# Where the inverse deviation of 52 layer norms is computed, in an eight-core decoder stack

### Which function is being tuned?

```python
def _layernorm(x, g, b):
    m = jnp.mean(x, axis=-1, keepdims=True)
    v = jnp.mean((x - m) ** 2, axis=-1, keepdims=True)
    return (x - m) / jnp.sqrt(v + EPS) * g + b        # EPS 1e-5; 1e-12 in layer 1

x1 = _layernorm(x + mha(x, x, causal), ...)           # layers 0, 1
x2 = _layernorm(x1 + mha(x1, context), ...)
x3 = _layernorm(x2 + relu(x2 @ w1 + b1) @ w2, ...)
...
h = _ln(x); x = x + mha(h, h)                         # layers 2, 3
h = _ln(x); x = x + mha(h, context)                   # layer 3: _ln(context)
x = x + ffn(_ln(x))                                   # layer 3: experts
```

### What was edited?

`rstd` goes from ScalarE to POOL. ScalarE computed ln(var + eps) and exp(-0.5 y), and VectorE refined the result in three linked steps (r = r (1.5 - 0.5 (var + eps) r^2)). POOL now adds eps and raises to the power -0.5, in two linked operations on 128x2 elements, and VectorE normalises with that. A constant of two columns replaces the two eps columns, and the two tiles `log_var` and `newton` go. `rstd` no longer makes ScalarE load its table of exp after a gelu. The list is in a new order throughout, with the same steps but for `warm`, which has 86 matmuls in all in place of 221; the diff shows its first eight lines before and after.

```diff
--- before.py
+++ after.py
@@ -96,103 +96,102 @@
 ORDER = """
-input_turn:0 zero_rows:0 q:0.0 k:0.0 warm:3 lengths:0.0 v:0.0 zero_rows:1 input_turn:1 zero_rows:3
-input_turn:2 warm:6 v:0.1 q:0.1 zero_rows:2 k:0.1 scores:0.0 lengths:0.1 exp:0.0 k:0.2 exp:0.1 q:0.2
-scores:0.1 input_turn:3 shift:0.0 shift:0.1 scores:0.2 turn:0.0 shift:0.2 scores:0.3 lengths:0.2 turn:0.1
-shift:0.3 q:0.3 k:0.3 pv:0.0 pv:0.1 exp:0.2 scale:0.0 exp:0.3 scale:0.1 add:0.0 scores:0.4 rstd:0.0 add:0.1
-warm:8 lengths:0.3 norm:0.0 turn:0.2 shift:0.4 scale:0.2 turn:0.3 pv:0.2 pv:0.3 scores:0.5 scale:0.3 add:0.2
-shift:0.5 exp:0.4 turn:0.4 add:0.3 ctx_mask:0 scores:0.6 v:0.2 exp:0.5 norm_turn:0.0 warm:7 turn:0.5 exp:0.6
-shift:0.6 ctx_mask:1 v:0.3 scale:0.4 rstd:0.1 pv:0.4 scale:0.5 add:0.4 add:0.5 q:1.0 pv:0.5 ctx_turn:1.0 k:1.0
-turn:0.6 warm:9 lengths:1.0 scores:0.7 rstd:0.2 norm:0.1 pv:0.6 exp:0.7 scores:1.0 norm:0.2 shift:0.7
...
+input_turn:0 zero_rows:0 v:0.0 q:0.0 zero_rows:1 input_turn:1 k:0.0 warm:7 lengths:0.0 input_turn:3 q:0.1
+zero_rows:3 input_turn:2 v:0.1 k:0.1 q:0.2 lengths:0.1 zero_rows:2 shift:0.0 shift:0.1 scores:0.0 scores:0.1
+shift:0.2 exp:0.0 k:0.2 scores:0.2 exp:0.1 turn:0.0 scores:0.3 lengths:0.2 shift:0.3 turn:0.1 pv:0.0 pv:0.1
+scale:0.0 rstd:0.0 scale:0.1 q:0.3 add:0.0 k:0.3 add:0.1 scores:0.4 warm:8 lengths:0.3 v:0.2 shift:0.4
+norm:0.0 shift:0.5 exp:0.2 exp:0.3 scale:0.2 turn:0.2 scores:0.5 scale:0.3 add:0.2 add:0.3 turn:0.3
+norm_turn:0.0 pv:0.2 exp:0.4 ctx_mask:0 ctx_mask:1 scale:0.4 pv:0.3 rstd:0.1 turn:0.4 shift:0.6 exp:0.5
+norm:0.1 pv:0.4 scores:0.6 scale:0.5 turn:0.5 exp:0.6 ctx_turn:1.0 pv:0.5 q:1.0 scores:0.7 rstd:0.2 weights:2
+k:1.0 add:0.4 norm_turn:0.1 add:0.5 ctx_mask:2 ctx_mask:3 warm:16 lengths:1.0 v:0.3 v:1.0 turn:0.6 q:1.1
...
@@ -298,7 +297,7 @@
     at, n = {}, 0
     for name, width in (("ident", P), ("head_of_eight", HP), ("causal", T), ("iota", T), ("head_of_all", 32),
                         ("own_head", H), ("own_rows", SB),
-                        ("eps_small", 1), ("eps_large", 1), ("zero", 1),
+                        ("zero", 1), ("minus_half", 2),
                         ("cos", SW), ("sin", SW)):
         at[name] = (n, width)
         n += width
@@ -453,9 +452,7 @@
 
 
         stat = sb("stat", [P, 2 * NU, 2])
-        log_var = sb("log_var", [P, 2 * NU])
         rstd = sb("rstd", [P, 2 * NU])
-        newton = sb("newton", [P, 2 * NU])
 
         logits = sb("logits", [P, NU, NE])
         best = sb("best", [P, NU, NE])
@@ -508,7 +505,6 @@
 
         vector_step = sem("vector_step")
         pool_step = sem("pool_step")
-        scalar_step = sem("scalar_step")
         rstd_done = sem("rstd_done")
         ring = Ring([work[:, k, :] for k in range(4)], [sem(f"bank_filled{k}") for k in range(4)],
                     [sem(f"bank_read{k}") for k in range(4)])
@@ -913,14 +909,6 @@
 
             @block.scalar
             def _(act):
-                steps_done = [0]
-
-                def link(i):
-
-                    steps_done[0] += 1
-                    i.then_inc(scalar_step, 1)
-                    act.wait_ge(scalar_step, steps_done[0])
-
                 def mask_high_heads(a, s):
 
                     wait_k8_slot(act, a, s)
@@ -935,7 +923,7 @@
                 gelu_loaded = False
                 for step in steps:
                     kind = step[0]
-                    if kind in ("rstd", "ctx_rstd", "exp", "gate_exp") and gelu_loaded:
+                    if kind in ("exp", "gate_exp") and gelu_loaded:
                         act.preload_act_table_set("natural_log_exp_and_others")
                         gelu_loaded = False
                     if kind == "expert_up" or step[:2] == ("ffn_up", 2):
@@ -944,21 +932,7 @@
 
                         act.wait_ge(columns_in, 16)
                         columns_there = True
-                    if kind in ("rstd", "ctx_rstd"):
-                        if kind == "rstd":
-
-                            act.wait_ge(stats_done, STATS_N[step[1:]])
-                            units, eps = slice(2 * step[2], 2 * step[2] + 2), NORMS[step[1]]["eps"]
-                        else:
-                            s = step[1]
-
-                            act.wait_ge(ctx_stats, s + 1)
-                            units, eps = slice(NU + 2 * s, NU + 2 * s + 2), CTX_NORM["eps"]
-                        link(nc.scalar.activation(log_var[:, units], stat[:, units, 1], ACT.Ln,
-                                                  bias=K("eps_small" if eps == EPS_SMALL else "eps_large")))
-                        nc.scalar.activation(rstd[:, units], log_var[:, units], ACT.Exp, scale=-0.5)\
-                            .then_inc(rstd_done, 1)
-                    elif kind in ("input_turn", "norm_turn", "ctx_turn"):
+                    if kind in ("input_turn", "norm_turn", "ctx_turn"):
                         s = step[-1]
                         bank = ring.wait_filled(act, step)
                         cols = slice(s * SW, (s + 1) * SW)
@@ -1112,15 +1086,6 @@
                         stats_sent[done.name] = stats_sent.get(done.name, 0) + 1
                         last_stats.append((done, stats_sent[done.name]))
                         i.then_inc(done, 1)
-
-                def refine(units, eps, n):
-
-
-                    dve.wait_ge(rstd_done, n)
-                    r1, t1 = rstd[:, units], newton[:, units]
-                    link(nc.vector.scalar_tensor_tensor(t1, stat[:, units, 1], eps, r1, ALU.add, ALU.mult))
-                    link(nc.vector.scalar_tensor_tensor(t1, t1, -0.5, r1, ALU.mult, ALU.mult))
-                    link(nc.vector.scalar_tensor_tensor(t1, t1, 1.5, r1, ALU.add, ALU.mult))
 
                 def heads(ap, k=T):
                     return ap.rearrange("p (h k) -> p h k", k=k)
@@ -1338,10 +1303,10 @@
                     elif kind == "norm":
                         r, s = step[1:]
                         src = res if r == LN_ONLY else raw
-                        refine(slice(2 * s, 2 * s + 2), NORMS[r]["eps"], RSTD_N[("rstd", r, s)])
+                        dve.wait_ge(rstd_done, RSTD_N[("rstd", r, s)])
                         for u in (2 * s, 2 * s + 1):
                             i = nc.vector.tensor_scalar(normed[:, u, :], src[:, u, :], stat[:, u, 0:1],
-                                                        newton[:, u:u + 1], ALU.subtract, ALU.mult)
+                                                        rstd[:, u:u + 1], ALU.subtract, ALU.mult)
                         i.then_inc(normed_done, 1)
                         dve.wait_ge(normed_done, NORM_N[(r, s)])
                     elif kind == "ctx_mask":
@@ -1362,10 +1327,10 @@
                             statistics(c_tok, u, ctx_stats if u % 2 else None, NU)
                     elif kind == "ctx_norm":
                         s = step[1]
-                        refine(slice(NU + 2 * s, NU + 2 * s + 2), CTX_NORM["eps"], RSTD_N[("ctx_rstd", s)])
+                        dve.wait_ge(rstd_done, RSTD_N[("ctx_rstd", s)])
                         for u in (2 * s, 2 * s + 1):
                             i = nc.vector.tensor_scalar(c_normed[:, u, :], c_tok[:, u, :], stat[:, NU + u, 0:1],
-                                                        newton[:, NU + u:NU + u + 1], ALU.subtract, ALU.mult)
+                                                        rstd[:, NU + u:NU + u + 1], ALU.subtract, ALU.mult)
                         i.then_inc(ctx_normed, 1)
                         dve.wait_ge(ctx_normed, s + 1)
                     elif kind == "pick":
@@ -1426,6 +1391,12 @@
                     i.then_inc(pool_step, 1)
                     pool.wait_ge(pool_step, steps_done[0])
 
+                def inverse_deviation(units, eps):
+
+                    link(nc.gpsimd.tensor_scalar(rstd[:, units], stat[:, units, 1], eps, None, ALU.add))
+                    nc.gpsimd.tensor_tensor(rstd[:, units], rstd[:, units], K("minus_half"), ALU.pow)\
+                        .then_inc(rstd_done, 1)
+
                 pool.wait_ge(const_in, 16)
                 for step in steps:
                     kind = step[0]
@@ -1441,6 +1412,18 @@
                             K("own_head").rearrange("p (h o) -> p h o", o=1).to_broadcast([P, H, T]),
                             late[:].rearrange("p (o k) -> p o k", o=1).to_broadcast([P, H, T]), ALU.mult)\
                             .then_inc(len_masked, 1)
+                    elif kind == "rstd":
+                        r, s = step[1:]
+                        units = slice(2 * s, 2 * s + 2)
+
+                        pool.wait_ge(stats_done, STATS_N[(r, s)])
+                        inverse_deviation(units, NORMS[r]["eps"])
+                    elif kind == "ctx_rstd":
+                        s = step[1]
+                        units = slice(NU + 2 * s, NU + 2 * s + 2)
+
+                        pool.wait_ge(ctx_stats, s + 1)
+                        inverse_deviation(units, CTX_NORM["eps"])
```

(77 more changed lines are left out.)

56 lines of the change are left out of this document (42 added, 14 removed).

### Where does the old version spend its time?

One profiled execution on the slowest core, in us unless ns is written; L12 is line 12 of the kernel. 1 busy time (PEld: TensorE's weight loads), 2 busy tenths in 40 slices (PEclk: granted clock), 3 DMA queues, 4 the chain that ended last, 5 costly groups with the idle time before them and its releaser, 6 DMA issues.

```text
span 680.3 us, 18407 instructions; the slowest of 8 cores (676.2 to 680.3 us)
## 1 busy us (share of the span) xinstructions
PE 629.7 (93%) x7381; PEld 484.9 (71%) x7381; DVE 526.8 (77%) x1283; ACT 388.5 (57%) x802; POOL 135.4 (20%) x140
## 2 busy tenths in 40 slices
...
## 3 DMA queue, kind: packets, MB, share of 16 engines
...
...
## 4 chain that ended last, share of the span: by engine, by line
PE 57%; DVE 27%; issue 8%; ACT 6%; DMA 1%; POOL 0%; SPq 0%; DVEq 0%; ACTq 0%
PE work L909 8%; PE work L679 8%; PE work L898 7%; DVE top L1252 5%; PE work L791 5%; PE work L852 4%; PE work L701 4%; DVE probs L1256 3%; PE work L688 3%; PE work L822 3%; PE work L808 2%; DVE normed L1343 2%; PE sc L769 2%; PE sc L737 2%; DVE stat L1107 2%
## 5 line engine op out<-in xcount | busy, mean ns | idle before, releaser
L1010 ACT ACTIVATE probs<-probs 128x1024 f32<-128x1024 f32 x64 | 66.9, 1053 | 50.3 <-DVE probs L1256 50.2
L1019 ACT ACTIVATE pT<-work 128x512 f32<-128x512 f32 x128 | 69.2, 595 | 45.3 <-PE work L791 44.9
L1062 ACT ACTIVATE hid_late<-work,col 128x256 f32<-128x256 f32 x144 | 59.6, 475 | 39.4 <-PE work L898 38.7
L1256 DVE TENSOR_TENSOR probs<-sc,top 128x1024 f32<-128x1024 f32 x64 | 78.4, 1224 | 2.8 <-PE work L791 0.7
L1252 DVE TENSOR_REDUCE top<-sc 128x16 f32<-128x1024 f32 x64 | 77.9, 1218 | 1.9 <-PE sc L769 0.6
L791 PE MATMUL work<-const,probs 128*128 128x128 f32 x512 | 70.7, 285 | 8.3 <-ACT probs L1010 5.6
L1414 DVE SCALAR_TENSOR_TENSOR raw<-work,gates,raw 128x128 f32<-128x128 f32 x64 | 22.5, 351 | 69.1 <-PE work L909 68.8
L791 PEld LDWEIGHTS work<-const,probs 128*128 128x128 f32 x512 | 59.1, 145 | 23.6 <-ACT probs L1010 11.3
L909 PE MATMUL work<-w_sb,hid_late 128*128 128x128 f32 x512 | 60.8, 276 | 1.3 <-ACT hid_late L1062 1.3
L909 PEld LDWEIGHTS work<-w_sb,hid_late 128*128 128x128 f32 x512 | 59.3, 192 | 2.9 <-ACT hid_late L1062 2.1
L898 PE MATMUL work<-hT,w_sb 128*128 128x256 f32 x256 | 59.4, 381 | 1.4 <-ACT hid_late L1062 1.4
...
## 6 DMA issues: line engine op xcount, KB each, us to landing
...
c_tok<-ctx SPq DMA_DIRECT2D x1, 512.0 KB, 11.1
...
```

The lines of the kernel that those rows point to most:

```text
L1010: nc.scalar.activation(probs[:, u % 2, :], probs[:, u % 2, :], ACT.Exp, scale=float(dk) ** -0.5).then_inc(exp_done, 1)
L1019: nc.scalar.activation(pT[:, u % 2, 4 * half:4 * half + 4, :], bank, ACT.Copy)\
L1062: nc.scalar.activation(hid(n if kind == "ffn_up" else 3, s)[:, f, :], bank[:, 0:SW], fn, bias=COL(bias, f)).then_inc(ring.read(job), 1)
L1256: nc.vector.tensor_tensor(probs4, S4, top4, ALU.subtract).then_inc(scores_read, 1)
```

### How fast was the old version?

| | |
|---|---|
| time, median of 3 | 681.49 us |
| profiled execution | 682.04 us, span of its slowest core 680.3 us (others 676.2 to 678.4) |
| TensorE busy | 629.7 us, 93% of the span |
| VectorE busy | 526.8 us, 77% |
| ScalarE busy | 388.5 us, 57% |
| POOL busy | 135.4 us, 20%, in 140 instructions |
| chain that ended last | TensorE 57%, VectorE 27%, no visible wait 8%, ScalarE 6% |
| POOL, 128x1024 elements | 1.90 us an operation |
| POOL, 128x256 elements | 0.73 us an operation |
| table loads of ScalarE | 18 of 1.28 us |
| fillers of TensorE (L644) | 221 |

### What did the forecast say?

VectorE was taken to bound the kernel where norms come thick, TensorE from 100 to 330 us. The sum was 681.5 - 6 - 6 - 1 - 2 + 4 = 670.5 us, 8 times in 10 between 661 and 683.

### What happened to the run time?

New time over old: 0.9658, so faster.

The changed kernel takes 657.98 us, the median of 4 runs (657.67 to 659.05), beside 681.52 us of the kernel before in the same session: a ratio of 0.9658, with an interval of 0.9641 to 0.9674. It is 23.5 us faster, where 11 us had been forecast. In some executions of a kernel the cores of one die show a lower granted clock and the time is longer; the ratios here leave these executions out.

What follows compares the result with a forecast made beforehand.

Steps and rivals of the forecast that it cites:

- The size of the work taken away: Three linked VectorE steps taken from each of 52 norms: 0.6 us a norm, 31 us of VectorE in all.
- The step that failed: Gains on the path: 6 us in the first 100 us, 6 us from 330 to 400 us, 1 us everywhere else.
- the reading: From 100 to 330 us TensorE has 223.5 of 230 us; nothing taken from another engine helps there.
- POOL's stall: A refining step takes 1.90 us beside an equally long POOL operation; not won, the normalising step meets it instead.
- The pair on POOL: POOL's two new operations on two elements, for each norm's deviation: under 1.5 us together.
- POOL's term: 4 us added for norms that wait behind POOL's 1.9 us operations.
- The forecast's 2 us for fillers: TensorE's fillers fall from 221 to 86; 7.4 us of chain between 28 and 120 us, most only filling waits: 2 us gained.
- The other side: Slow or queued POOL power adds about 1 us to some 20 norms, clock lower without fillers: 690 us; slower given 0.17.

### Why it came out 23.5 us faster and not 11

The main cause is the three refining steps on VectorE. With them left out of the kernel before, and nothing else changed, it took 656.9 us beside 680.8 us: 23.9 us, the whole measured gain. The other two parts cancel. POOL's power in place of ScalarE's log and exp cost 10.1 us in the old list (667.1 against 656.9 us), and the new list took 9.1 us of it back (the changed kernel's 658.0 us).

- **The size of the work taken away was right, in part by luck.** The forecast put it at 0.6 us on each of 52 norms, 31 us. With the steps alone left out VectorE was 30.7 us less busy (526.8 to 496.1 us). It is made up otherwise: some 25 us of steps at 0.16 us, and 6 us of stalls beside POOL that went with them, of which the forecast had said that nothing is won.
- **The step that failed is where that work lies on the path.** The forecast gave 6 us to the first 100 us or so, 6 us to the stretch from 330 to 400 us, and 1 us to everywhere else, since TensorE was taken to bound the rest: 13 us in all. With the steps left out the span fell by 25.2 us: 2.7 us up to 116 us, 3.1 us from there to 304 us, 7.6 us up to 388 us, and 11.7 us from 388 to 547 us. The count of norms was off too. The forecast had about 11 in the early stretch and some 16 from 330 to 400 us. The trace before has 5 refinings in the first 100 us (7 up to 116 us) and 11 from 330 to 400 us. Of the other norms, 14 lie between 116 and 304 us and 19 between 388 and 547 us, and from that last stretch the forecast took no row. The kernel before in it, and the kernel without refining over nearly the same work, each on its slowest core (columns: stretch, length, busy us of TensorE, its weight loads, VectorE, ScalarE and POOL, granted clock, DMA share, GB/s):

```profile
388.00:547.00 159.00, 145.86 (x1739) 105.55 (x1739) 143.84 (x338) 120.11 (x247) 38.82 (x35) 0.96 0.01 2
```

```profile
375.00:522.00 147.00, 139.23 (x1741) 101.65 (x1741) 129.16 (x279) 119.06 (x246) 38.54 (x35) 0.99 0.01 2
```

VectorE was busy 143.8 of 159 us there before, against 145.9 for TensorE: 90% and 92%. Neither bounds it alone, and the list hands each stream from one to the other, which would put a wait of either on the path. At 0.6 us each the 19 norms would be worth 11.4 us, and 11.7 us came, but that match is partly chance, for the granted clock of TensorE (1 is 2.4 GHz) rose as well, from 0.96 to 0.99. The same work on core 5, which had the full clock in it in both kernels:

```profile
388.80:543.60 154.80, 140.72 (x1749) 100.59 (x1749) 143.38 (x338) 119.78 (x247) 38.36 (x35) 1.00 0.01 2
```

```profile
374.30:520.60 146.30, 138.21 (x1751) 100.61 (x1751) 129.23 (x279) 119.10 (x247) 38.45 (x35) 1.00 0.01 2
```

At the same clock the steps were worth 8.5 us there, three quarters of their own time. The other 3 us of the slowest core went with the clock. TensorE's idle time fell from 13.1 to 7.8 us in the stretch; that the shorter waits gave the clock back is likely but not shown by itself.
- **From 100 to 330 us the reading held in the main.** TensorE is busy 223.5 of 230 us before, and the forecast said that nothing helps there; leaving the steps out won 3.1 us between 116 and 304 us, of the 8.4 us that 14 norms at 0.6 us make.
- **POOL's stall does move on, but only about half of it.** The forecast said that where POOL holds up a refining step it would hold up the normalising one instead. The refining steps took 38.9 us where undisturbed ones make 25 us; the normalising steps rose by 7.6 us once they were gone. So about half of the stall moved and the rest was won. The Trainium skill, page "SBUF — State Buffer", section "Who interferes with whom", says that POOL's port pair is VectorE's second one, that this shared pair is an exclusive lock, and that a VectorE instruction with two inputs in SBUF contends with a POOL instruction that reads SBUF. The traces agree: in the kernel before a refining step of 0.16 us lasted 1.90 us, beside a POOL operation of 1.90 us that began 0.03 us earlier.
- **The pair on POOL was sized rightly, its cost was not.** Under 1.5 us was said, and 0.22 + 0.71 us with the hand-over is 1.0 us. For norms that wait behind POOL's other work 4 us were added. With the new operations in the old list the cost was 10.1 us: VectorE waited 16.9 us for the deviation where it had waited 3.0 us for ScalarE's. It falls into the work up to 116 us (4.8 us) and between 304 and 388 us (6.8 us), about the two stretches in which POOL has most other work (39.1 of the first 100 us and 28.4 of the 70 us from 330 us on, before). At 335.6 us VectorE stood 4.7 us while POOL did three residual operations and another norm's pair. Without the addition of eps 3.5 us came back. So in the old list POOL's term was mis-sized by 6 us.
- **The new list repairs this.** VectorE's wait for POOL fell from 16.9 to 5.2 us, still in 8 waits, and the time by 9.1 us, which leaves POOL's net cost at 1 us, below the 4 us that the sum held. How much is order and how much the 135 fillers fewer is not settled. It isn't plain removal of the late fillers: with the last 65 dropped from the kernel before it took 684.4 us, 0.5% longer. The forecast's 2 us for fillers rest on those between 28 and 120 us, and no run leaves out these alone, so this term stays open.
- **The list seems fitted to one set of costs.** With refining put back into the changed kernel the lowest time was 689.5 us, 31.5 us over it; the same steps are worth 23.9 us in the old list. ScalarE's log and exp, unrefined, took 690.2 us in the new list, with 34 of the `rstd` standing later in it, and 656.9 us in the old one. In both of these kernels of the new list the granted clock was lower too (0.961 to 0.974 in the cores of the first, 0.970 to 0.978 in cores 0 to 3 of the second, 0.979 to 0.995 in the changed kernel), and fit and clock are not parted.
- **The other side came in one half, and was outweighed.** It had the power slow and the clock down. POOL's pair takes 1.0 us where ScalarE's two operations took 0.30 and 0.20 us, and in the new list VectorE waited for it only 5.2 us in all. The clock did fall: to 0.93 and 0.90 in the first two stretches of 50 us (1.00 and 0.97 before), where fillers went from 90 to 41. The changed kernel on its slowest core, and on core 5 over the same work:

```profile
0.00:115.10 115.10, 96.70 (x1058) 61.28 (x1058) 94.08 (x222) 59.65 (x110) 53.32 (x57) 0.93 0.35 96
```

```profile
0.00:109.40 109.40, 90.11 (x1057) 57.13 (x1058) 93.75 (x222) 59.81 (x110) 53.47 (x57) 1.00 0.35 101
```

Three cores of the changed kernel kept the full clock up to here and took 109.4 to 110.8 us, the slowest 115.1 us. So the lower clock cost the slowest core some 5 us in a run that was still 1.3 us quicker here than before. Whether the missing fillers lowered it no run shows. Over the whole span the mean clock of the slowest core is 0.979 beside 0.981.
